# A one-core transformer block: batch 0 first in the opening, softmax exponentials kept in PSUM, shorter reciprocal roots, another static order

**Profile.** How to read it: one execution, slowest core, us unless ns; L and a number is a source line. 1 busy time by engine, 2 the same in 40 slices (tenths; PEclk the granted TensorE clock), 3 DMA queues, 4 the chain that set the end, 5 groups by cost and what they waited for, 6 DMA issues and landing times.

```text
span 171.2 us, 3373 instructions
## 1 busy us (share of the span) xinstructions
PE 146.6 (86%) x1003; PEld 106.8 (62%) x1003; DVE 122.4 (72%) x485; ACT 115.6 (68%) x300; POOL 73.2 (43%) x125
## 2 busy tenths in 40 slices
PE   7979999898875774795769899987997999999992
PEld 2645694445342642544557686776786888899991
DVE  3289892999999999999999849999087741154101
ACT  3013430798589959887898699978999759623630
POOL 2123556489889975897587841120002210002000
PEclk9969975999999785558999999999999999999998
DMA  4999906036990999679874961892742620302011
GB/s 142 296 384 423 419 33 123 0 68 120 182 127 14 175 205 191 131 85 153 155 136 53 175 132 31 124 147 73 124 86 40 123 61 4 61 0 61 4 31 31
DMA packets 54897, 21.08 MB, mean 123 GB/s; under 512 B 51040, under 2 KB 53472, under 8 KB 54368
## 3 DMA queue, kind: packets, MB, share of 16 engines
q1 hardware_dynamic: 54880, 20.88, 56.8%
HBM read 7.24 MB, written 1.05 MB: 48 GB/s over the span
## 4 chain that ended last, share of the span: by engine, by line
DVE 37%; PE 31%; DMA 9%; POOL 7%; ACT 6%; issue 5%; SPq 2%; DVEq 0%; ACTq 0%
PE ps_f L847 10%; DVE ps_u L646 9%; DVE p L652 9%; DMA pT<-p 6%; PE ps_f1a L834 5%; PE ps_f1b L834 5%; DMA sm<-small_dram 4%; PE ps_qk L760 3%; DVE nmax L646 3%; PE ps_f1a L725 2%; DVE stack L638 2%; DVE qk L611 2%; ACT e L493 2%; DVE o_sum L658 2%; DVE ss L616 2%
## 5 line engine op out<-in xcount | busy, mean ns | idle before, releaser
L493 ACT ACTIVATE e<-ps_u,nmax 128x128 f32<-128x128 f32 x128 | 36.4, 387 | 4.0 <-DVE nmax L646 4.0
L847 PE MATMUL ps_f<-hidT,wfc 128*128 128x256 f32 (+1 forms) x160 | 33.7, 344 | 0.0
L646 DVE CUSTOM_DVE_ANT_0 ps_u<-ps_u,sm 128x128 f32<-128x128 f32 x128 | 32.9, 320 | 0.6 <-PE ps_u L780 0.5
L652 DVE TENSOR_TENSOR p<-e,p 128x512 f16<-128x512 f32 x32 | 25.1, 805 | 8.0 <-ACT p L501 7.9
L847 PEld LDWEIGHTS ps_f<-hidT,wfc 128*128 128x128 f32 x160 | 24.7, 191 | 2.1
L435 POOL TENSOR_TENSOR xT<-x1T,g2b 128x256 f32<-128x256 f32 x8 | 4.9, 615 | 43.5 <-DVE x1T L552 43.5
L501 ACT CAST p<-e 128x512 f16<-128x512 f32 x32 | 19.9, 661 | 2.0 <-DMA pT<-p 1.8
L760 PE MATMUL ps_qk<-wqkv,h1T 128*128 128x512 f32 x32 | 19.3, 733 | 0.9 <-ACT h1T L457 0.9
L834 PE MATMUL ps_f1a<-h2T,wfc 128*128 128x256 f32 (+1 forms) x80 | 17.5, 341 | 1.1 <-ACT hidT L532 1.1
L384 POOL TENSOR_TENSOR rstd<-ln_a,power 128x1 f32<-128x1 f32 (+1 forms) x13 | 9.5, 730 | 19.7 <-DVE ln_a L577 10.2
L646 DVE DVE_READ_ACCUMULATOR2_ANT nmax<- 128x1 f32 x128 | 17.6, 138 | 0.0
(11 more groups left out here) (95 smaller groups left out, 292.4 us busy)
## 6 DMA issues: line engine op xcount, KB each, us to landing
wfc<-w_fc_dram SPq DMA_DIRECT2D x2, 1024.0 KB, 13.7
wada<-w_ada_dram SPq DMA_DIRECT2D x1, 1024.0 KB, 8.8
xT<-x_T_dram SPq DMA_DIRECT2D x1, 1024.0 KB, 11.0
out_dram<-outT SPq DMA_DIRECT2D x8, 128.0 KB, 2.2
wqkv<-w_qkv_dram SPq DMA_DIRECT2D x1, 768.0 KB, 6.3
xn<-x_tok_dram SPq DMA_DIRECT2D x3, 256.0 KB, 7.2
wada<-w_ada_dram SPq DMA_DIRECT2D x1, 512.0 KB, 4.5
pT<-p SPq DMA_TRANSPOSE x32, 3.3
```

Of the source, the lines that this page charges most:

```text
L493: last = nc.scalar.activation(e[:, i % EB, h], ps_u[i % 2][:, h * S:(h + 1) * S], ACT.Exp, scale=-1.0, bias=nmax[:, i % 2, h:h + 1])
L646: last = nc.vector.tensor_tensor_reduce(out=sc, in0=sc, in1=mask, scale=-1.0, scalar=F32_MAX, op0=ALU.add, op1=ALU.min, accum_out=nmax[:, ...
L652: nc.vector.tensor_tensor(p16[:, i % PB, 1], e[:, i % EB], p16[:, i % PB, 0], ALU.subtract).then_inc(p_lo, 1)
L847: last = nc.tensor.matmul(ps_f2[:, c * GW:c * GW + n], wfc2[:, m, c * P:(c + 1) * P], hidT[:, g % 2, m, 0:n], start=(m == 0 and c == 0), s ...
```

**Old kernel.**

| what | value |
|---|---|
| time, median of 3 runs (lowest, highest) | 174.54 us (172.96, 175.28) |
| profiled execution: its own time, span in the profile | 173.02 us, 171.2 us |
| busy PE, DVE, ACT, POOL | 146.6, 122.4, 115.6, 73.2 us |
| shares of the chain that ended last: DVE, PE, DMA, POOL, ACT | 37, 31, 9, 7, 6% |
| granted clock of PE, mean (1 is full) | 0.917 |

**Computes.**

```python
ada = (silu(cond) @ Wada.T + bada).reshape(B, 1, 6, C)
gamma1, gamma2, scale1, scale2, shift1, shift2 = [ada[:, :, i, :] for i in range(6)]
# attention: 16 heads of 16 channels; q and k are brought to unit length
h   = ln(x) * (scale1 + 1) + shift1
qkv = h @ Wqkv.T + bias
qn, kn = q / |q| * exp(min(scale_log, log 100)),  k / |k|
p   = softmax(qn @ kn.T + mask)
x   = x + ((p @ v) @ Wproj.T + bproj) * gamma1
# feed-forward, 1024 hidden channels
h   = gelu_tanh((ln(x) * (scale2 + 1) + shift2) @ Wfc1.T + bfc1)
out = x + (h @ Wfc2.T + bfc2) * gamma2
```

**Modification.**

- The steps of all engines stand in another order; in the opening the steps of batch 0 stand earlier. The second modulation product is cut in four steps of 8 matrix products with others between, the last one followed by the `wproj` products; "1 +" of the scales is put on the bias ahead.
- `exp` writes over the scores in PSUM, and `p_hi` and `p_lo` read from there. The tile `e` is gone. The next scores of a bank wait for `p_lo` of two units before, no longer for `exp`.
- The root of q's and k's norms is by one step of higher order and one Newton step (8 instructions for 12 on DVE, 10 for 12 on POOL).
- The low half of k is made on DVE for all batches. Of the three parts of v the second no longer waits for the first.
- `fill` steps: 24 products in place of 40 within the list, 11 in place of 9 ahead of it; three products more behind the scores of each of units 0 to 13.

```diff
 PLAN["PE"] (first steps)
-        fill:0 fill:1 ada:0 vb:0 flip_x:0 fill:2 fill:3 flip_x:1 qk:0 v:0 fill:4 fill:5 fill:6 fill:7 flip_x:2
-        qk:1 v:1 ada:1 qk:2 scores:0 scores:1 flip_x:3 fill:8 fill:9 qk:3 v:2 scores:2 scores:3 fill:10 fill:11
+        fill:0 ada:0 flip_x:0 fill:1 fill:2 vb:0 qk:0 fill:3 fill:4 flip_x:1 fill:5 ada:1 v:0 qk:1 v:1 fill:6
+        ada:2 flip_x:2 fill:7 ada:3 flip_x:3 qk:2 ada:4 qk:3 v:2 scores:0 scores:1 v:3 fill:8 fill:9 flip_x:4
...
 PLAN["DVE"] (batch 1 to 4, units 0 to 8)
-        read_qk:2 max:0 sums:2 max:1 p_lo:0 read_qk:3 max:2 p_lo:1 sums:3 max:3 p_lo:2 lo_k:1 lo_q:1 read_qk:4
-        o:0 p_lo:3 sums:4 lo_q:2 lo_k:2 read_qk:5 max:4 max:5 o:1 sums:5 max:6 max:7 p_lo:4 p_lo:5 o_div:0
+        ada:1 read_qk:3 max:0 sums:3 max:1 p_lo:0 max:2 p_lo:1 lo_k:1 lo_q:1 read_qk:4 lo_q:2 max:3 lo_k:2
+        p_lo:2 read_qk:5 p_lo:3 sums:4 o:0 max:4 max:5 sums:5 o:1 p_lo:4 o_div:0 p_lo:5 max:6 lo_q:3 lo_k:3
...
 PLAN["POOL"] (first steps)
-        rstd1:0 rstd1:1 rstd1:2 rstd1:3 rstd1:4 v_parts:0 v_parts:1 xg1:0 xg1:1 xg1:2 xg1:3 xg1:4 xg1:5
-        qk_norm:1 unit:1 v_parts:2 unit:2 xg1:6 qk_norm:2 unit:3 xg1:7 unit:4 v_parts:3 lo_k:3 v_parts:4 lo_k:4
+        rstd1:0 rstd1:1 rstd1:2 rstd1:3 rstd1:4 v_parts:0 v_parts:1 qk_norm:1 unit:1 unit:2 xg1:0 v_parts:2
+        v_parts:3 xg1:1 xg1:2 xg1:3 xg1:4 xg1:5 xg1:6 qk_norm:2 unit:3 unit:4 v_parts:4 xg1:7 qk_norm:3 xg2:0
...
 exp
-                    if i >= EB:
-                        act.wait_ge(p_lo, i - EB + 1)
-                        last = nc.scalar.activation(e[:, i % EB, h], ps_u[i % 2][:, h * S:(h + 1) * S], ACT.Exp,
-                                                    scale=-1.0, bias=nmax[:, i % 2, h:h + 1])
+                        sc = ps_u[i % 2][:, h * S:(h + 1) * S]
+                        last = nc.scalar.activation(sc, sc, ACT.Exp, scale=-1.0, bias=nmax[:, i % 2, h:h + 1])
 p_hi
-                    nc.scalar.copy(p16[:, i % PB, 0], e[:, i % EB]).then_inc(p_hi, 1)
+                    nc.scalar.copy(p16[:, i % PB, 0], ps_u[i % 2][:, :].rearrange("p (h s) -> p h s", h=UH)).then_inc(p_hi, 1)
 p_lo
-                    nc.vector.tensor_tensor(p16[:, i % PB, 1], e[:, i % EB], p16[:, i % PB, 0],
-                                            ALU.subtract).then_inc(p_lo, 1)
+                    nc.vector.tensor_tensor(p16[:, i % PB, 1], ps_u[i % 2][:, :].rearrange("p (h s) -> p h s", h=UH),
+                                            p16[:, i % PB, 0], ALU.subtract).then_inc(p_lo, 1)
 scores
                     if i >= 2:
-                        pe.wait_ge(e_done, i - 1)
+                        pe.wait_ge(p_lo, i - 1)
...
                     last.then_inc(s_ps, 1)
+                    if i < WARM_UNITS:          # 14
+                        fill("f1b", 3)
 qk_norm of batch 0 (DVE); on POOL the same with one instruction for each operation
-                    for _ in range(NEWTON):     # 3
-                        link(nc.vector.tensor_tensor(t, y, y, ALU.mult))
-                        link(nc.vector.tensor_tensor(t, t, x, ALU.mult))
-                        link(nc.vector.tensor_scalar(t, t, -0.5, 1.5, ALU.mult, ALU.add))
-                        link(nc.vector.tensor_tensor(y, y, t, ALU.mult))
+                    link(nc.vector.tensor_tensor(t, y, y, ALU.mult))
+                    link(nc.vector.tensor_tensor(t, t, x, ALU.mult))
+                    link(nc.vector.tensor_scalar(c, t, 0.375, -1.25, ALU.mult, ALU.add))
+                    link(nc.vector.tensor_tensor(t, t, c, ALU.mult))
+                    link(nc.vector.scalar_tensor_tensor(out=y, in0=t, scalar=1.875, in1=y, op0=ALU.add, op1=ALU.mult))
+                    link(nc.vector.tensor_tensor(t, y, y, ALU.mult))
+                    link(nc.vector.scalar_tensor_tensor(out=t, in0=t, scalar=-0.5, in1=x, op0=ALU.mult, op1=ALU.mult))
+                    link(nc.vector.scalar_tensor_tensor(out=y, in0=t, scalar=1.5, in1=y, op0=ALU.add, op1=ALU.mult))
 ada (PE)
-                    t0, t1 = (0, 4) if i == 0 else (4, 12)
+                    t0, t1 = (0, 4) if i == 0 else (2 * i + 2, 2 * i + 4)
...
-                    if i == 1:
+                    if i == ADA_STEPS - 1:      # 4: then the wproj products
 v_parts (POOL)
-                    link(nc.gpsimd.tensor_tensor(v_mid[:, r], v_sb[:, r], v3[:, w, :, 0:D], ALU.subtract))
-                    link(nc.gpsimd.tensor_scalar(v3[:, w, :, PW:PW + D], v_mid[:, r], 1.0, None, ALU.mult))
+                    nc.gpsimd.tensor_tensor(v_mid[:, r], v_sb[:, r], v3[:, w, :, 0:D], ALU.subtract)
+                    link(nc.gpsimd.tensor_tensor(v3[:, w, :, PW:PW + D], v_sb[:, r], v3[:, w, :, 0:D], ALU.subtract))
 low half of k: POOL's step for batches 3 to 7 is gone, DVE's `lo_k` (line 638) serves all batches
```

More of the change, by code:

```diff
@@ L43 @@
 GW = 2 * S
-LO_POOL = (3, 4, 5, 6, 7)
 PW = D + 1
@@ L52 @@
 NPART = 4
-EB = 3
+WARM_UNITS = 14
 PB = 4
-FILLS = 9
+FILLS = 11
 LN_EPS = 1e-6
@@ L72 @@
 S1, SH1, G1, S2, SH2, G2 = (KC * i for i in range(6))
+ADA_STEPS = 5
 ADA_ORDER = (2, 4, 0, 3, 5, 1)
@@ L93 @@
[L93 to L102, removed]
@@ new lines @@
+        fill:0 ada:0 flip_x:0 fill:1 fill:2 vb:0 qk:0 fill:3 fill:4 flip_x:1 fill:5 ada:1 v:0 qk:1 v:1 fill:6
+        ada:2 flip_x:2 fill:7 ada:3 flip_x:3 qk:2 ada:4 qk:3 v:2 scores:0 scores:1 v:3 fill:8 fill:9 flip_x:4
+        scores:2 qk:4 scores:3 flip_x:5 fill:10 fill:11 qk:5 v:4 values:0 values:1 scores:4 scores:5 values:2
+        values:3 scores:6 flip_x:6 scores:7 qk:6 flip_o:0 values:4 scores:8 proj:0 v:5 scores:9 values:5
+        scores:10 values:6 values:7 scores:11 values:8 scores:12 flip_x1:0 values:9 flip_o:1 scores:13 flip_x:7
@@ new lines @@
+        proj:1 scores:14 qk:7 flip_x1:1 values:10 scores:15 values:11 v:6 scores:16 flip_o:2 values:12 flip_h2:0
+        scores:17 values:13 proj:2 flip_h2:1 scores:18 values:14 values:15 v:7 fc1:0 fc1:1 values:16 scores:19
+        scores:20 flip_x1:2 fc1:2 fc1:3 fc1:4 fc1:5 fc2:0 fc2:1 fc2:2 fc1:6 flip_o:3 fc1:7 fc2:3 scores:21
+        scores:22 values:17 fc2:4 proj:3 fc2:5 values:18 values:19 fc2:6 flip_x1:3 scores:23 flip_h2:2 values:20
+        fc2:7 scores:24 flip_o:4 proj:4 flip_h2:3 scores:25 values:21 flip_x1:4 fc1:8 values:22 fc1:9 values:23
@@ new lines @@
+        scores:26 scores:27 flip_h2:4 fc1:10 fc1:11 flip_o:5 fc1:12 values:24 fc2:8 proj:5 values:25 fc1:13
+        flip_x1:5 fc2:9 fc2:10 fc1:14 scores:28 scores:29 flip_h2:5 fc1:15 fc2:11 fc1:16 fc1:17 values:26
+        values:27 fc2:12 fc2:13 fc2:14 fc2:15 flip_o:6 scores:30 scores:31 fc1:18 fc1:19 proj:6 values:28 fc2:16
+        fc2:17 flip_x1:6 fc1:20 fc1:21 values:29 fc2:18 fc2:19 flip_h2:6 fc1:22 fc2:20 fc1:23 values:30 fc1:24
+        values:31 fc2:21 fc2:22 flip_o:7 fc2:23 proj:7 fc1:25 fc2:24 flip_x1:7 fc1:26 fc1:27 fc2:25 fc1:28
@@ new lines @@
+        fc1:29 fc2:26 fc1:30 flip_h2:7 fc1:31 fc2:27 fc2:28 fc2:29 fc2:30 fc1:32 fc1:33 fc2:31 fc1:34 fc1:35
+        fc2:32 fc1:36 fc1:37 fc2:33 fc1:38 fc1:39 fc2:34 fc2:35 fc2:36 fc2:37 fc2:38 fc2:39""",
+    "ACT": """
+        modulate1:0 modulate1:1 square:0 read_v:0 read_v:1 modulate1:2 hi_q:0 modulate1:3 hi_k:0 square:1
+        square:2 read_v:2 square:3 exp:0 p_hi:0 read_v:3 exp:1 modulate1:4 p_hi:1 hi_k:1 hi_q:1 hi_q:2 hi_k:2
+        exp:2 modulate1:5 p_hi:2 square:4 exp:3 p_hi:3 square:5 exp:4 p_hi:4 exp:5 p_hi:5 read_v:4 hi_q:3 hi_k:3
+        modulate1:6 hi_q:4 exp:6 p_hi:6 hi_k:4 exp:7 read_o:0 p_hi:7 square:6 exp:8 p_hi:8 exp:9 p_hi:9 exp:10
+        p_hi:10 hi_k:5 exp:11 read_v:5 p_hi:11 hi_q:5 read_x1:0 exp:12 read_o:1 p_hi:12 hi_q:6 modulate1:7
+        exp:13 p_hi:13 hi_k:6 exp:14 read_x1:1 p_hi:14 square:7 read_v:6 exp:15 p_hi:15 read_o:2 exp:16 p_hi:16
+        modulate2:0 exp:17 modulate2:1 p_hi:17 exp:18 read_v:7 p_hi:18 gelu:0 read_x1:2 gelu:1 gelu:2 gelu:3
+        hi_k:7 gelu:4 hi_q:7 gelu:5 exp:19 exp:20 p_hi:19 p_hi:20 read_o:3 gelu:6 gelu:7 exp:21 p_hi:21 exp:22
+        read_x1:3 p_hi:22 modulate2:2 exp:23 read_o:4 p_hi:23 exp:24 modulate2:3 p_hi:24 read_x1:4 exp:25
+        p_hi:25 gelu:8 gelu:9 modulate2:4 gelu:10 read_o:5 gelu:11 gelu:12 exp:26 exp:27 read_x1:5 p_hi:26
+        p_hi:27 gelu:13 gelu:14 modulate2:5 gelu:15 exp:28 exp:29 p_hi:28 p_hi:29 gelu:16 gelu:17 read_o:6
+        gelu:18 gelu:19 exp:30 exp:31 read_x1:6 p_hi:30 p_hi:31 gelu:20 gelu:21 modulate2:6 gelu:22 gelu:23
+        gelu:24 read_o:7 gelu:25 read_x1:7 gelu:26 gelu:27 gelu:28 gelu:29 modulate2:7 gelu:30 gelu:31 gelu:32
@@ L126 @@
[L126 to L130, removed]
@@ L131 @@
-        norm2:4 out:0 out:1 max:27 o:11 max:28 o_div:5 p_lo:25 p_lo:26 p_lo:27 p_lo:28 max:29 o:12 max:30 x1:5
-        o:13 o_div:6 stats2:5 p_lo:29 p_lo:30 norm2:5 x1:6 max:31 out:2 stats2:6 out:3 norm2:6 o:14 p_lo:31 o:15
-        o_div:7 out:4 out:5 x1:7 stats2:7 norm2:7 out:6 out:7""",
-    "POOL": """
-        rstd1:0 rstd1:1 rstd1:2 rstd1:3 rstd1:4 v_parts:0 v_parts:1 xg1:0 xg1:1 xg1:2 xg1:3 xg1:4 xg1:5
```

(103 more changed lines are left out.)

30 lines of the change are left out of this document (1 added, 29 removed).

**Forecast.** It took the opening's waits, then DVE in attention, then PE from 90 us as limits. Sum: 174.5 - 2.5 (opening) - 0.1 (DVE) - 0.5 (roots, POOL) - 1.0 (clock) = about 170.5 us, range 166.0 to 175.0 us.

**After the run.** Slower: a run takes 0.69% more time than it did.

| | before | after |
|---|---|---|
| median of 20 runs each (lowest, highest), us | 172.80 (170.32, 176.82) | 173.37 (171.98, 175.17) |
| ratio to before, 95% interval | 1 | 1.0069 (1.0040 to 1.0099) |
| profiled execution: its own time, span, us | 173.02, 171.2 | 174.96, 173.2 |
| busy PE, DVE, ACT, POOL, us | 146.6, 122.4, 115.6, 73.2 | 149.5, 122.9, 118.1, 58.6 |
| mean granted clock | 0.917 | 0.951 |

The two kernels are the same within 2%; if anything the changed one is slower by 0.7%. All ratios here compare only the fast runs of each kernel, those within 1.5% of its fastest, so 1.0069 is not the ratio of the two medians (1.0033).

The account below looks back on a forecast made before the run.

Parts of the forecast that it names:

- 2.5 us from the opening: Opening: wproj products and last quarter of the second modulation product move behind qk of batch 2; about 2.7 us leave, 2.5 counted.
- DVE's account: Attention: p_lo saves DVE 4.0 us, the low half of k gives back 3.9 us, so DVE gains nothing there.
- DVE's list would go on setting the pace: Attention: DVE was taken as full, 29.73 of 30 us between 45 and 75 us.
- the 0.5 us for shorter roots and a less loaded POOL: Attention: shorter roots and a less loaded POOL may give about 0.5 us.
- The 1 us for the clock: Added fills go into PE's idle time and should raise the clock; 1 us counted for products that come out earlier.
- the change leaves the last stage as it is: From 90 us on PE sets the pace; the change leaves this alone, so a gain must come from starting it earlier.
- The way to the other side: Closed loop of PE, DVE, ACT over two score banks: 0.3 us lost in some 20 units, about 176.5 us; no own chance.

**Why the prediction missed.**

The forecast was 170.5 us, 2.3% faster than the 174.5 us then known, out of four terms. The kernel measured 173.37 us as against 172.80 before, a ratio of 1.0069. That 173.37 lies inside the stated 166.0 to 175.0 us is luck: the kernel before had 174.54 us on three runs and 172.80 on twenty, and the forecast gain of 4 us didn't come.

**The step that failed first: 2.5 us from the opening.** The prediction took 2.7 us of modulation and output-weight products from ahead of q and k of batch 2, because they lay on the chain of waits, and counted 2.5 us of it as a gain at the end. They did go, and q and k of batch 2 came 3.4 us earlier (26.27 to 22.89 us), but the first scores start at 30.07 us as against 29.96 before. They wait for batch 0 alone, whose transposes start at 24.34 us (24.58 before) and land at about 30 us. Shown by a run of the kernel before with half of these products left out: the first scores, at 29.11 us, still waited 1.48 us for the transpose of q, and the ratio was 1.0077 (1.0028 to 1.0126), no gain. Another run with the old opening and the whole product has them at 29.23 us, so leaving half of it out moved them by hardly more than 0.1 us. The chain that ended last had led through the product only because batch 2 was the next thing waited for; behind it stood another wait, not 2.5 us but at most 1 us away.

**DVE's account came out in size, though not for the reason given.** The remainder `p_lo` was to fall to 680 ns, the time of an operation that reads PSUM, and measured 684; it saved 3.5 us (4.0 foreseen). But its median was 686 ns before as well: what went are delays beside POOL, as told below. The low half of k on DVE was to cost 3.9 us and cost 4.3. DVE is busy 122.9 us as against 122.4.

**That DVE's list would go on setting the pace was the second error,** and the 0.5 us for shorter roots and a less loaded POOL hung on it. In the kernel before it does: DVE is busy 44.55 of the 45 us from 45 to 90 us, and moving the low half of k of batches 3 to 7 to it, alone, gave a ratio of 1.0195 (1.3 us by the medians). In the changed kernel DVE is idle 5.1 us in that stretch, and leaving nearly all of that work out (2.9 us, of which 1.5 ahead of the feed-forward) gave 1.0078 (1.0002 to 1.0154) as against 1.0069, no gain that shows. What a unit needs one step after another (scores, maxima, exp, rounding, remainder, transposes) and the order of the lists seem to set the pace now; that is argued from these two runs and not shown by one of its own.

**The 1 us for the clock did not come.** Up to 45 us PE now has the full clock (a granted 1.00, the level of 2.4 GHz; 0.83 before, up to 31 us), but from 45 to 90 us the mean granted clock is 0.81 before and after, and the feed-forward's first product starts at 90.64 us as against 89.70. The added fills are no cost either: with those behind the scores left out the ratio was 1.0196.

**That the change leaves the last stage as it is was wrong by about 1 us.** From the feed-forward's first product to the end it took 81.5 us before and 82.6 us after. Other traces say the same: 80.6 to 81.3 us in three with the old order, 81.8 to 83.3 us in five with the new one (one more, with two gelu steps moved ahead, took 88.6). What costs it wasn't found. The new order changes ScalarE's function table twice more in this stage, at 1.28 us each, but the one trial to save these two loads delayed a unit and decided nothing.

**The way to the other side was named wrongly too:** the closed loop over two score banks was to be the danger. With the exponentials back in SBUF, and the loop open, the kernel became slower, 1.0257 as against 1.0069. Busy time on exp grew by 0.6 us, on rounding by 0.9 and on the remainder by 1.8, all in the path of a unit; the sum, 3.3 us, is about the 1.9% measured. The sum is an argument (the granted clock was lower as well), the ratio is shown.

**The main cause, outright:** the change brings PE's full stretch no earlier. The start of attention stays where batch 0's transposes put it (30.07 us as against 29.96); that is shown. From 31 to 90 us DVE now works 53.1 us in place of 57.9 and stands idle 5.9 us in place of 1.1. A part of its work stands later, and what else left the stretch didn't bring the feed-forward forward: it starts at 90.64 us as against 89.70. From 90 us on PE is nearly full in both kernels, and the end follows. Three things stay open. Which place of the new order causes DVE's idle time: altering the one at 50 to 52 us gave 1.0032, with an interval from 0.9978 to 1.0087. Whether the low half of k back on POOL is a gain: 0.985, but on five runs between 168.63 and 174.75 us, and against the run that left this work out. And how much the delay of two small DVE operations at 32 us, told below, costs: they took 1.3 to 1.6 us more in six of seven traces of the new order than at the same place in the kernel before.

**What to carry to other kernels.**

Before counting a piece of the chain of waits as a gain, look for the wait that stands next behind it: here the transposes of batch 0 were at most 1 us away. Work saved on an engine is worth its time only as long as this engine has no idle time in the new order too; count its busy time in the stretch after the change, and test by leaving work out. A step that many units pass one after another (here exp, rounding, remainder) can be worth more than work beside it on the same engine: here 3.3 us of the first kind went with 1.9% of the time, 2.9 us of the second with none that shows.

**What the runs showed of the hardware.**

**An operand in PSUM keeps DVE clear of POOL.** p_lo with its operand in SBUF took 675 ns at least, 686 in the median and 1651 at most; with it in PSUM 678, 684 and 692. The two lines, before and after (least/median/most ns):

```profile
L652 DVE TENSOR_TENSOR p<-e,p x32: 675/686/1651, 33.8 to 145.3; 128x512 f16<-128x512 f32 x32
```

```profile
L640 DVE TENSOR_TENSOR p<-ps_u,p x32: 678/684/692, 34.9 to 146.1; 128x512 f16<-128x512 f32 x32
```

The mean fell by 121 ns, and the median by 2: the gain is the stretching that went. All eleven that took over 720 ns before ran while POOL worked; in the changed kernel 19 of the 32 ran beside POOL, and none took over 692. That POOL has less to do in the new order isn't the reason: with the exponentials back in SBUF, in the new order, the stretching was there again:

```profile
L644 DVE TENSOR_TENSOR p<-e,p x32: 674/684/1147, 34.9 to 147.8; 128x512 f16<-128x512 f32 x32
```

The Trainium skill, "SBUF — State Buffer", section "SBUF: two separate sides", says that a DVE operation with two SBUF inputs and a GpSimd operation that reads SBUF hold a port pair one after the other for the whole instruction; these lines agree.

**Small operations were hit harder.** In the changed kernel's profiled execution two operations on 128x32, 182 ns in the median, took 0.86 and 0.98 us, and both stand on the chain that ended last; DVE's timeline, then POOL's:

```profile
32.17 0.86 DVE L602 TENSOR_SCALAR ss<-ss 128x32 f32<-128x32 f32 x1
33.07 0.98 DVE L530 TENSOR_SCALAR qk_y<-ss 128x32 int32<-128x32 int32 x1
33.97 0.29 DVE L634 CUSTOM_DVE_ANT_0 ps_u<-ps_u,sm 128x128 f32<-128x128 f32 x1
```

```profile
31.94 2.07 POOL L407 TENSOR_TENSOR qk<-qk,qk_y 128x512 f32<-128x512 f32 x2
```

They end at 33.03 and 34.05 us, POOL's two operations, 1.06 us each, at about 33.0 and 34.0. These two read a single tile in SBUF, unlike `p_lo`. The same pair took 1.7 to 1.9 us in six of seven traces of the new order, and 0.36 us at the same place in the kernel before, where such delays fall elsewhere (0.69 us for one of them at 67.6 us). In the profiled execution of the kernel with units 2 to 6 altered, the same program up to there, which is the seventh, both got in ahead of POOL's, which start at 31.63 us:

```profile
30.92 0.31 DVE L602 TENSOR_SCALAR ss<-ss 128x32 f32<-128x32 f32 x1
31.26 0.18 DVE L530 TENSOR_SCALAR qk_y<-ss 128x32 int32<-128x32 int32 x1
31.35 0.29 DVE L634 CUSTOM_DVE_ANT_0 ps_u<-ps_u,sm 128x128 f32<-128x128 f32 x1
```

The maxima of unit 1 then start at 31.35 in place of 33.97 us, of which the two operations make 1.4 us, and that execution spans 169.4 us. The other 1.3 us is an earlier landing of batch 0's transposes, with the first scores at 28.81 us in place of 30.07. How long the second of these transposes takes to land differs between executions: 4.21 us in the one, at most 3.42 us in the other (issued at 25.39 us). That the two together make a part of the spread of several us between runs of one kernel is likely, but wasn't tested.

**A change of ScalarE's table took 1.28 us and next to nothing beside it.** In the changed kernel a gelu ends at 99.12 us, and the exp behind the load starts at 100.44:

```profile
98.65 0.47 ACT L515 ACTIVATE hidT<-ps_f1b,sm 128x256 f32<-128x256 f32 x1
99.14 1.28 ACT L477 ACT_TABLE_LOAD   x1
100.44 2.15 ACT L477 ACTIVATE ps_u<-ps_u,nmax 128x128 f32<-128x128 f32 x8
```

The Trainium skill, "ScalarE: Activation LUTs", section "What ACT_TABLE_LOAD costs", puts the load at about 1283 ns, as here, and a drain of about 1380 ns beside it, 2.66 us in all; the trace shows 1.32 us from the end of the one function to the start of the other, and this measurement decides.
